# A two-layer graph and expert kernel: second phase without a hardware loop, gathers of two pairs in turn, weight splits moved

## The edit

Five things change. `pipeline` loses its loop, so that all steps are written out on every engine. The two tiles of the first pair are gathered in two chains each: rounds 0 and 2 add into `acc`, rounds 1 and 3 go to a new buffer `g_side`, and VectorE adds the two (`add_side`). From then on the rounds of two pairs alternate: a step issued rounds 2 and 3 of pair s+2 and 0 and 1 of pair s+3; it now issues round 0 of pair s+3, round 3 of pair s+2, and rounds 1 and 2 of pair s+3. The splits of the second weights T1, B21 and B22 are no longer made by VectorE in one piece at the end of the first phase but between the steps of the start of the second phase, and those of ScalarE and of T2, T3, T4 and the low rows are moved in a like manner. Last, some semaphores are merged. The diff, cut to its core (the calls of `pipeline` lose their first argument; `SPLIT_AT` renumbers the order of the splits):

```diff
@@ -63,7 +63,7 @@
 
 
 SLOT_OF = {B11: B11, T1: T1, B22: T2, B21: B21, T2: T3, T3: T4, T4: B22}
-SPLIT_AT = {B11: 4, T1: 8, B21: 12, B22: 16, "narrow": 17, "low": 18, "step": 19, T2: 23, T3: 27,
+SPLIT_AT = {B11: 4, "narrow": 5, T1: 9, B21: 13, "low": 14, B22: 18, "step": 19, T2: 23, T3: 27,
             T4: 31}
 
 F_C12A, F_C22A, F_C22, F_C11, F_C21, F_C12 = range(1, 7)
...
@@ -151,15 +151,8 @@
         return 32 * self.uses(a, DEEP) + (16 if self.mod(a, DEEP) == DEEP - 1 else 0)
 
 
-def pipeline(eng, body, last):
-    a = DEEP
-    b = (PAIRS2 - 3) // DEEP * DEEP
-    for i in range(0, a):
-        body(Pair(i // DEEP, i % DEEP))
-    with eng.Fori(a // DEEP, b // DEEP) as k:
-        for q in range(DEEP):
-            body(Pair(k, q))
-    for i in range(b, last + 1):
+def pipeline(body, last):
+    for i in range(last + 1):
         body(Pair(i // DEEP, i % DEEP))
 
 
...
@@ -339,6 +332,10 @@
             [row_at, xn_free[1], xn_free[2], xn_free[3], xn_free[4], tail_at, xn_free[0],
              xn_free[5]])]
         g = [sb(f"g{q}", [P, D], F32, o) for q, o in enumerate((xn_free[3], xn_free[4], tail_at))]
+
+
+        g_side = [sb(f"g_side{t}", [P, D], F32, w_end + 16 * HALF + 32 * HALF * t)
+                  for t in range(2)]
         at[0] = hrow_at
         bl_lo, o = place("bl_lo", [KLOW, 3, HALF], F32R)
         bl_raw = sb("bl_raw", [KLOW, 3, HALF], F32, o)
...
@@ -902,7 +899,10 @@
             rest_stored(pool, PAIRS - 1)
             for q in range(2):
                 nc.gpsimd.memset(g[q][:], 0.0).then_inc(g_zeroed, 1)
-            pool.wait_ge(g_zeroed, 3)
+            pool.wait_ge(done, product_at(PAIRS - 1, S3))
+            for t in range(2):
+                nc.gpsimd.memset(g_side[t][:], 0.0).then_inc(g_zeroed, 1)
+            pool.wait_ge(g_zeroed, 5)
             pool.wait_ge(row_copied, 3)
             pool.wait_ge(r_in[DEEP - 1], 16)
             pool.wait_ge(r_in[0], 32)
...
@@ -917,7 +917,7 @@
                 rest_stored(pool, PAIRS)
                 nc.gpsimd.memset(spill_low[:], 1.0).then_inc(g_zeroed, 1)
                 nc.gpsimd.memset(xg[:], 0.0).then_inc(g_zeroed, 1)
-                pool.wait_ge(g_zeroed, 5)
+                pool.wait_ge(g_zeroed, 7)
                 nc.gpsimd.affine_select(out=spill_low[:], in_=spill_low[:], compare_op=ALU.is_gt,
                                         fill=0.0, base=0, pattern=[[-1, P]],
                                         channel_multiplier=1).then_inc(spill_low_ok, 1)
...
@@ -949,13 +949,21 @@
                     .then_inc(acc_rstd_ok, 1)
 
             z0 = Pair(0, 0)
-            def fill(a, t, r, n):
-
-                before_it = ROUNDS * a + r
-                if before_it > 0:
-                    pool.wait_ge(g_fill[t], 16 * before_it)
-                    carry_wait(n)
-                add_tile(z0, a, t, r, g_fill[t])
+            def fill(t, r, n):
+
+                pool.wait_ge(g_fill[t], 16 * (2 + r))
+                carry_wait(n)
+                add_tile(z0, 1, t, r, g_fill[t])
+
+            def put_aside(t, r, at):
+
+                nc.gpsimd.indirect_dma_start(
+                    g_side[t][:], None, h_dram, bass.IndirectOffsetOnAxis(ap=at, axis=0),
+                    bounds_check=NPAD - 1, oob_is_err=False).then_inc(g_aside[t], 16)
+
+            def slot_of(t, r):
+                n = t * ROUNDS + r
+                return row_now[0][:, n:n + 1]
 
             carry_wait(14)
             add_rows(acc[0], row_first[:, 0:1], g_first[0])
...
@@ -963,23 +971,28 @@
                 put_first(q, g_first[q])
             pool.sem_inc(rows_ready, 1)
             for t in range(2):
-                fill(0, t, 0, 0)
+                add_tile(z0, 0, t, 0, g_fill[t])
+                put_aside(t, 1, slot_of(t, 1))
             power(0)
             for t in range(2):
-                fill(0, t, 1, 32 + t)
-            for r in range(2, ROUNDS):
-                for t in range(2):
-                    fill(0, t, r, 30 + 2 * r + t)
+                pool.wait_ge(g_fill[t], 16)
+                carry_wait(32 + 2 * t)
+                add_tile(z0, 0, t, 2, g_fill[t])
+                pool.wait_ge(g_aside[t], 16)
+                carry_wait(33 + 2 * t)
+                add_rows(g_side[t], slot_of(t, 3), g_aside[t])
+            rest_in(z0, 1)
+            carry_wait(36)
+            for t in range(2):
+                add_tile(z0, 1, t, 0, g_fill[t])
             power(1)
-            rest_in(z0, 1)
             for t in range(2):
-                fill(1, t, 0, 38 + t)
+                fill(t, 1, 37 + t)
+            for t in range(2):
+                fill(t, 2, 39 + t)
             power(2)
             for t in range(2):
-                fill(1, t, 1, 40 + t)
-            for r in range(2, ROUNDS):
-                for t in range(2):
-                    fill(1, t, r, 38 + 2 * r + t)
+                fill(t, 3, 41 + t)
             slots_of(z0, 2)
             rest_in(z0, 2)
             carry_wait(46)
...
@@ -989,36 +1002,38 @@
             carry_wait(47)
             add_pair(z0, 2, 1)
 
+            def round_of(s, a, r, n):
+
+                if r > 0:
+                    added(s, a, r - 1)
+                carry_wait(n)
+                add_pair(s, a, r)
+
+            round_of(z0, 2, 2, 48)
+
             def step(s):
                 c = 22 + 4 * (s.q % 2)
-                if s.has(2):
-                    added(s, 2, 1)
-                    carry_wait(c)
-                    add_pair(s, 2, 2)
                 if s.has(1):
                     power(s.tile(1, 1))
-                if s.has(2):
-                    added(s, 2, 2)
-                    carry_wait(c + 1)
-                    add_pair(s, 2, 3)
                 if s.has(3):
                     if s.filled(1):
                         for t in range(2):
-                            pool.wait_ge(g_fill[t], 32 * ROUNDS)
+                            pool.wait_ge(g_fill[t], 16 * (2 + ROUNDS))
                     else:
                         added(s, 1, 3)
                     slots_of(s, 3)
                     rest_in(s, 3)
-                    carry_wait(c + 2)
-                    add_pair(s, 3, 0)
+                    round_of(s, 3, 0, c)
+                if s.has(2):
+                    round_of(s, 2, 3, c + 1)
+                if s.has(3):
+                    round_of(s, 3, 1, c + 2)
                 if s.has(2):
                     power(s.tile(2, 0))
                 if s.has(3):
-                    added(s, 3, 0)
-                    carry_wait(c + 3)
-                    add_pair(s, 3, 1)
-
-            pipeline(pool, step, PAIRS2 - 2)
+                    round_of(s, 3, 2, c + 3)
+
+            pipeline(step, PAIRS2 - 2)
 
         @block.scalar
         def _(act):
...
@@ -1262,16 +1277,13 @@
                 if p + 1 < PAIRS:
                     others_high(p + 1)
 
+            act.wait_ge(weights_in[7], 48)
+            nc.scalar.activation(narrow_hi[:], narrow_raw[:], ACT.Copy).then_inc(rest_hi_ok, 1)
             right_high(T1)
             right_high(B21)
-            right_high(B22)
-            act.wait_ge(weights_in[7], 48)
-            nc.scalar.activation(narrow_hi[:], narrow_raw[:], ACT.Copy).then_inc(rest_hi_ok, 1)
             act.wait_ge(bl_in, 32)
             nc.scalar.activation(bl_hi[:, 0:2, :], bl_raw[:, 0:2, :], ACT.Copy) \
                 .then_inc(rest_hi_ok, 1)
-            act.wait_ge(bl_step_ok, 1)
-            nc.scalar.activation(bl_hi[:, 2, :], bl_raw[:, 2, :], ACT.Copy).then_inc(rest_hi_ok, 1)
 
             def norm(n, a, *waits):
 
...
@@ -1339,9 +1351,12 @@
             norm(0, 0)
             for v, n in ((0, A11), (1, A12)):
                 y_high(-1, n, bt[v][:], (za_done, v + 1))
-            right_high(T2)
+            right_high(B22)
             act.wait_ge(y_done, 1)
             nc.scalar.activation(third_bank[1][:], first_bank[1][:], ACT.Copy).then_inc(y_begun, 1)
+            act.wait_ge(bl_step_ok, 1)
+            nc.scalar.activation(bl_hi[:, 2, :], bl_raw[:, 2, :], ACT.Copy).then_inc(rest_hi_ok, 1)
+            right_high(T2)
             narrow_out(-1, 1)
             norm(1, 1, (za_done, 2))
             exponent(-1, 1)
...
@@ -2001,9 +2016,6 @@
             residual(PAIRS - 1, 0, (C11, C12))
             residual(PAIRS - 1, 1, (C22, C21))
 
-            right_low(T1)
-            right_low(B21)
-            right_low(B22)
             dve.wait_ge(rest_hi_ok, SPLIT_AT["narrow"])
             nc.vector.tensor_tensor(narrow_lo[:], narrow_raw[:], narrow_hi[:].bitcast(F32),
                                     ALU.subtract).then_inc(rest_lo_ok, 1)
...
@@ -2072,7 +2084,7 @@
 
             def pair_statistics(s, a, t):
                 if s.filled(a):
-                    dve.wait_ge(g_fill[t], 16 * ROUNDS * (s.pair(a) + 1))
+                    dve.wait_ge(g_fill[t], 16 * (2 + ROUNDS * s.pair(a)))
                 else:
                     dve.wait_ge(g_in[s.mod(a, 2)], 32 * ROUNDS * (s.uses(a, 2) - 1))
```

(77 more changed lines are left out.)

## What the kernel has to compute

```python
import jax, jax.numpy as jnp
# x (10000, 1024) f32; src, dst (5000,) i32: a random graph, dst sorted and denser at low numbers
def _layernorm(x, axis=-1, eps=1e-05):
    m = jnp.mean(x, axis=axis, keepdims=True)
    v = jnp.var(x, axis=axis, keepdims=True)
    return (x - m) / jnp.sqrt(v + eps)

def _L0_gnn_ref(x, edge_index, W, b):            # W (1024, 1024)
    num_nodes = x.shape[0]
    self_idx = jnp.arange(num_nodes, dtype=edge_index.dtype)
    ei = jnp.concatenate([edge_index, jnp.stack([self_idx, self_idx], axis=0)], axis=1)
    row, col = (ei[0], ei[1])
    h = jnp.einsum('nd,od->no', x, W) + b
    deg = jnp.zeros((num_nodes,), dtype=h.dtype).at[row].add(1.0)
    deg_inv_sqrt = deg ** (-0.5)
    norm = deg_inv_sqrt[row] * deg_inv_sqrt[col]
    msg = norm[:, None] * h[col]
    return jax.ops.segment_sum(msg, row, num_segments=num_nodes)

def _L0_ffn_ref(x, base_W, base_b, shared_A, shared_B, routed_A, routed_B, router_W, router_b):
    E, R, K = (6, 16, 2)                         # base_W (1024, 1024)
    base_out = jnp.einsum('bsi,oi->bso', x, base_W) + base_b
    shared_out = jnp.einsum('bsr,or->bso', jnp.einsum('bsi,ri->bsr', x, shared_A), shared_B)
    gate = jax.nn.softmax(jnp.einsum('bsi,ei->bse', x, router_W) + router_b, axis=-1)
    topk_w, topk_i = jax.lax.top_k(gate, K)
    sparse_w = jnp.sum(jax.nn.one_hot(topk_i, E, dtype=gate.dtype) * topk_w[..., None], axis=-2)
    sparse_w = sparse_w / (jnp.sum(sparse_w, axis=-1, keepdims=True) + 1e-06)
    h = jnp.einsum('bsi,eri->bser', x, routed_A)
    routed_outs = jnp.einsum('bser,eor->bseo', h, routed_B)
    return base_out + shared_out + jnp.einsum('bseo,bse->bso', routed_outs, sparse_w)

edge_index = jnp.stack([src, dst])
x = x + _L0_gnn_ref(_layernorm(x), edge_index, W, b)
x = x + _L0_ffn_ref(_layernorm(x)[None], ...)[0]
```

## The kernel as it stood

| | before |
|---|---|
| median of three executions, us | 2042.78 (2038.26 to 2043.79) |
| profiled execution, its time, us | 2044.74 |
| its span, us | 2043.0 |
| TensorE matmul busy | 1935.7 us, 95% |
| VectorE busy | 1466.5 us, 72% |
| ScalarE busy | 908.7 us, 44% |
| GpSimd busy | 937.5 us, 46% |
| mean granted TensorE clock | 0.987 |

### Profiler output for the unedited kernel

How to read it: one execution, slowest core, us unless ns; L and a number is a source line. 1 busy time by engine, 2 the same in 40 slices (tenths; PEclk the granted TensorE clock), 3 DMA queues, 4 the chain that set the end, 5 groups by cost and what they waited for, 6 DMA issues and landing times.

```text
span 2043.0 us, 31611 instructions
## 1 busy us (share of the span) xinstructions
PE 1935.7 (95%) x9583; PEld 1613.6 (79%) x9583; DVE 1466.5 (72%) x3526; ACT 908.7 (44%) x1533; POOL 937.5 (46%) x964
## 2 busy tenths in 40 slices
PE   7999999999999999947999999999999999999999
PEld 6778777777787888836878878788888878888887
DVE  6878888888776777755666767677767767776775
ACT  4455555555555555534333333333334333343342
POOL 1712444444424500146555555555555555555550
PEclk9999999999999999979999999999999999999999
DMA  6524455455444453474323333333333333333321
GB/s 245 213 101 153 163 187 175 160 185 179 160 151 144 148 166 145 155 248 118 82 73 102 105 82 95 91 98 104 103 82 92 102 87 100 103 101 84 94 60 61
DMA packets 148959, 260.20 MB, mean 127 GB/s; under 512 B 56077, under 2 KB 75357, under 8 KB 148822
## 3 DMA queue, kind: packets, MB, share of 16 engines
q1 hardware_dynamic: 99478, 237.85, 33.2%
q0 software_dynamic: 49344, 20.85, 8.0%
HBM read 273.80 MB, written 129.74 MB: 198 GB/s over the span
## 4 chain that ended last, share of the span: by engine, by line
issue 35%; PE 28%; POOL 21%; DVE 10%; ACT 2%; DMA 2%; POOLq 0%; DVEq 0%; SPq 0%; ACTq 0%
POOL acc L863 8%; PE bo L1537 4%; PE bo L1541 4%; PE bo L1539 4%; POOL piece L832 2%; POOL counted L799 2%; PE bo L1397 2%; PE bo L1401 2%; PE bo L1399 2%; POOL xpw L741 2%; POOL pw L948 2%; POOL counts L813 2%; POOL slots L820 2%; DVE acc L2161 2%; POOL tick_pool L716 1%
## 5 line engine op out<-in xcount | busy, mean ns | idle before, releaser
L863 POOL DMA_INDIRECT acc<-h_rows,row_now x312 | 505.5, 1620 | 111.6 <-issue 111.1
L1397 PE MATMUL bo<-wr_hi,left_hi 128*128 128x512 f32 x1008 | 400.1, 397 | 4.5 <-ACT bo L1149 3.1
L1401 PE MATMUL bo<-wr_hi,left_lo 128*128 128x512 f32 x1008 | 394.0, 391 | 0.0
L1399 PE MATMUL bo<-wr_lo,left_hi 128*128 128x512 f32 x1008 | 393.4, 390 | 0.0
L741 POOL TENSOR_TENSOR xpw<-xpin,neg_half 128x1 f32<-128x1 f32 x79 | 72.6, 919 | 491.5 <-DVE xpin L1705 491.5
L1537 PE MATMUL bo<-wr_hi,sum_hi 128*128 128x512 f32 x624 | 249.2, 399 | 9.2 <-DVE acc L2161 7.2
L1539 PE MATMUL bo<-wr_lo,sum_hi 128*128 128x512 f32 x624 | 244.5, 392 | 0.0
L1541 PE MATMUL bo<-wr_hi,sum_lo 128*128 128x512 f32 x624 | 244.2, 391 | 0.0
L1397 PEld LDWEIGHTS bo<-wr_hi,left_hi 128*128 128x128 f32 x1008 | 189.8, 188 | 42.6 <-issue 5.7
L1401 PEld LDWEIGHTS bo<-wr_hi,left_lo 128*128 128x128 f32 x1008 | 189.7, 188 | 40.1
L1399 PEld LDWEIGHTS bo<-wr_lo,left_hi 128*128 128x128 f32 x1008 | 190.0, 189 | 37.1
(11 more groups left out here) (231 smaller groups left out, 4275.8 us busy)
## 6 DMA issues: line engine op xcount, KB each, us to landing
xn<-x SPq DMA_DIRECT2D x79, 512.0 KB, 3.9
r_rows<-xn SPq DMA_DIRECT2D x79, 512.0 KB, 2.6
acc<-r_rows SPq DMA_DIRECT2D x79, 512.0 KB, 4.4
out<-acc SPq DMA_DIRECT2D x79, 512.0 KB
h_rows<-hrow SPq DMA_DIRECT2D x144, 256.0 KB, 3.9
acc<-h_rows,row_now POOLq DMA_INDIRECT x312
wr_raw<-w_t SPq DMA_DIRECT2D x16, 256.0 KB, 6.1
piece<-base_t SPq DMA_DIRECT2D x64, 64.0 KB, 2.8
```

Of the source, the lines that this page charges most:

```text
L863: nc.gpsimd.indirect_dma_start(to[:], None, h_dram, bass.IndirectOffsetOnAxis(ap=at, axis=0), bounds_check=NPAD - 1, oob_is_err=False, com ...
L1397: nc.tensor.matmul(ps, left_hi[n][:, k, :], wr_hi[n][:, k, :], start=False, stop=False, skip_group_check=True)
L1399: nc.tensor.matmul(ps, left_hi[n][:, k, :], wr_lo[n][:, k, :], start=False, stop=False, skip_group_check=True)
L1401: last = nc.tensor.matmul(ps, left_lo[n][:, k, :], wr_hi[n][:, k, :], start=False, stop=(k == 3), skip_group_check=True)
```

## Timing with the edit

Faster: a run takes 1.8% less time than it did.

The changed kernel takes 2004.43 us (2003.67 to 2005.89), against 2042.44 us before; the ratio is 0.9818 with a 95% interval of 0.9801 to 0.9835. The span of the profiled execution fell by 41.5 us, from 2043.0 to 2001.5 us.

What follows compares the result with a forecast made beforehand. The prediction took TensorE to bound both phases, with gains only where it stands still: 6 - 3 + 4 + 14 = 21 us saved, so 2042.8 becomes about 2022 us, between 2009 and 2036 us.

Steps and rivals of the forecast that it cites:

- the stretch between the phases: Between the phases, where TensorE waits 27.20 us for the first normalised tile: 6 - 3 + 4 us saved.
- The loop's edges: Loop of steps 4 to 35: writing it out removes eight edges at 1.8 us each, saving 14 us.
- should stay hidden behind a full TensorE: Second phase steps: the new order of gather rounds was to cost nothing, as TensorE stays busy.
- The case for a slower kernel: Every step: late statistics, normalising and transposes add 0.7 us in 39 steps, 27 us, giving 2056 us; slower had chance 0.05.
- an earlier first gather: Between the phases: moving the twelve splits away lets the first gather start about 6 us sooner.
- the added gathers: Start of second phase: two further gathers issued before the first power, at 1.03 and 0.30 us of gap each, lose about 3 us.
- the two chains: First pair's gathers: a round of about 5.5 us goes, an addition of some 1.3 us comes, 4 us saved.
- the twelve splits on VectorE: End of first phase: VectorE's 7.30 us of splits hold off GpSimd, whose one-column multiply before the first gather takes 6.75 us.

## Looking back

### Why the prediction came out too small

**The main cause.** The changed kernel gains because TensorE is never held up in any of the 35 steps behind the start: they take 944.6 us instead of 977.0, which is 32.4 of the 41.5 us by which the span fell. Two things had held it. One was the loop: at each of its seven back edges VectorE stood still for about 4 us, in two stops with no releaser in the profile, and 2.8 us of that reached TensorE, some 20 us in all. The other was the gathers at the start of the second phase: from the second step on and up to the first back edge the steps took 28 to 30.6 us instead of 27.0, which cost 9.2 us in the first six and about 4 us more around that edge. The remaining 8.9 us came from the stretch between the phases.

**Most of it came with the new start.** With the new start alone (two chains for the first pair, splits moved; loop and old order kept) the 35 steps took 952.8 us, 24.2 us less than before, and the kernel 2013.64 us against 2036.49 beside it. The first six steps were fast, and VectorE stopped once per edge and not twice, so that an edge cost 1.1 to 1.3 us in place of 2.8. Taking the loop out gave the last 8 to 9 us.

**Where the 21 us fell short.** Two terms of the sum failed. The loop's edges were put at 14 us and took 20, and the slow steps behind the start, 13 us, were put at nothing. The stretch between the phases was put at 7 us and gave 8.9. Together that is 41.3 of the 41.5 us by which the span fell; the medians differ by 38 us.

**The loop's edges were mis-sized.** The prediction gave 14 us for eight edges at 1.8 us, from the idle time that a stretch of 50 us showed (1.94 us). An edge costs 2.8 us, and eight passes have seven edges. The idle time printed for TensorE is not all that a stop costs: around one edge the printed waits were 0.69, 1.06 and 0.18 us, while the matmul ahead of the first began at 1308.81, the next at 1309.89, and the matmuls of this stream otherwise follow each other every 0.23 us, which makes 0.85 us where 0.69 is printed. The distance between the same instruction of two steps, 29.90 us at an edge against 27.0 us, gives the cost directly. The Trainium skill, page "Perfetto Trace Analysis", section "Summary: the profiler window per engine type", says that TensorE's end in a profile is an estimate; the trace agrees, as a matmul is shown with 0.39 us and the next begins 0.23 us later.

**The reading of the loop as a term to be added was wrong.** Writing the loop out was taken to give its 14 us whatever else was done. In fact its worth hangs on the other parts. Done alone it made the kernel slower, 2054.0 us against 2042.6, because the 35 steps then took 28.2 us each on average. Put back into the changed kernel alone it cost 9.4 us. So the value of this part went from a loss of 11 us to a gain of 9 us with the state of the others.

**The slow steps were not priced.** In the kernel before the 250 us from 1000 us on had 11.6 us of idle TensorE, of which only the 2 us of one edge were in the sum. The prediction said that the new order "should stay hidden behind a full TensorE"; TensorE was not full there. With the old order, GpSimd waits for round 1 of a pair to land and issues round 2 before it makes the power of the next tile. In the kernel with only the loop written out, a tile's statistics finished at 1641.84 and their power began at 1646.04; TensorE lost 33.7 us to such late tiles between 1000 and 1960 us. With the new order nothing has to land ahead of that power: written-out loop and new order together, on the old start, took 944.5 us for the 35 steps instead of 985.6, and GpSimd's waits for gathers fell from 258.3 to 27.3 us.

**The case for a slower kernel was wrong in its sign.** As the strongest way to a slower kernel the prediction had the new order make power and transposes late in every step. It is the old order that does so, in the pace in which the gathers are behind.

**Order and start each keep the steps fast.** With the loop written out, the new order did so on the old start (944.5 us for the 35 steps). With the new start and the old order the first steps took 27.0 us as well, and the kernel took 2007.5 us, only 3 us more than the changed one, though its profiled execution fell back to mostly 27.7 to 28.8 us per step at about 1780 us. New order and old start with the loop kept was not run. With neither, the kernel stayed behind to its end without the loop; with the loop, the kernel before took 26.7 to 27.1 us in the steps between its edges once the first edge was past. That the stop at the first edge let the gathers get ahead fits this and was not tried.

**Between the phases the size was near, in part by luck.** The prediction had 7 us net (6 for an earlier first gather, 3 lost to the added gathers, 4 for the two chains); 8.9 us came. It held that the twelve splits on VectorE keep GpSimd's one-column multiply, which stands ahead of the first gather, waiting for 6.75 us. In the kernel before the multiply did end with VectorE's work, at 899.46 where the split behind the twelve ended at 899.40, and it takes 0.19 us in the changed kernel, where the first gather begins 7.0 us sooner. But with the splits in the same place it took 0.54 us (only the loop written out), 0.20 us (loop written out and new order) and 0.37 us (the changed kernel with the splits put back). The first two have the gathers and splits of the start as before, and still their starts took 94.8 and 96.1 us in place of 101.3. So 5 to 6.5 of the 8.9 us also came without that part of the change. So the long wait goes with the splits only in some executions, and what decides it stays open; that moving the splits is worth the 6 us is not shown. The Trainium skill, page "SBUF — State Buffer", section "SBUF: two separate sides", calls the port pair that VectorE and GpSimd share an exclusive lock, held for the whole instruction by the one that starts first while the other fully blocks. A split takes about 0.6 us (twelve in 7.30 us), so the 0.37 us beside the splits agree with a wait for the rest of one; the 6.75 us would take a loss of the lock to one split after another, which no run here shows.

The added gathers, put at 3 us, cost nothing at the first power: GpSimd had issued them and then still waited 1.16 us for the statistics. The two chains brought the 4 us: from the first gather to the statistics of the first pair it took 25.3 us in place of 29.1. TensorE's stop was 21.7 us in the changed kernel and 21.3 to 22.3 us in the three others with the splits moved, against 22.4 to 22.8 us in the kernels with the splits in the old place and a short multiply, and 27.2 us before. So most of the shorter stop is the multiply.

### What to carry to other kernels

On an engine whose queue holds both long asynchronous work and short steps of another chain, put the short step ahead of any wait for the long work, and let the rounds of two independent groups alternate so that a landing is hidden behind another issue. Such a pipeline can have two paces, so one change made alone can show the wrong sign: compare the time from step to step along the whole run, not only the totals. Price a hardware loop by the distance between equal instructions across its back edge, on every engine, and look for "issue" gaps at the first instructions of its body.

### What the runs showed of the hardware that was not expected

A back edge of a loop held VectorE for 2.4 to 2.6 us at the first instruction of the body, and in one placement of the code for another 1.6 us at the next. In the changed kernel and in the two others with the loop written out on the old start no such stop is among VectorE's waits between 1000 and 1960 us. A packet on a DMA queue that carries instructions goes with each stop: with two stops at each of seven edges the queue moved 91 packets, with one stop 84. The Trainium skill, page "Runtime: NRT & Kernel Launch", section "Instruction fetch mechanics", says that fetching ahead is sequential and that a taken branch to a target outside the current window waits for a fetch. The packets agree with that, though no run here moved the body on purpose.

The one-column multiply of GpSimd took 0.20, 0.37, 0.54 and 6.75 us beside the same twelve VectorE operations in four kernels.
